# Attention prologue of a one-core layer: product of query weights first, context rotated in place on VectorE, maxima in two pairs of banks

### Which function is being tuned?

```python
x = x + _L0_xattn_ref(_layernorm(x), ctx_512, ...)      # the stage whose prologue is changed
x = x + _L0_attn_ref(_layernorm(x), ...)
x = x + _L0_ffn_ref(_layernorm(x), ...)

# _L0_xattn_ref: H, K, D_C, D_CQ, R = 16, 128, 128, 384, 64
q_hk = (hidden_q @ Wq.T).reshape(b, s, H, K)
q_big = einsum('bshk,hkq->bshq', q_hk, w_kc_q)
kv_rope = kv_c * cos[None] + _rotate_half(kv_c) * sin[None]
q_r = einsum('bshq,hqr->bhsr', q_big, W_qr)
k_r = einsum('bld,hdr->bhlr', kv_rope, W_kr)
attn = softmax(einsum('bhsr,bhlr->bhsl', q_r, k_r))
ctx_c = einsum('bhsl,bld->bhsd', attn, kv_rope)
ctx_lat = einsum('bhsd,hkd->bshk', ctx_c, w_kc_kv)
out = ctx_lat.reshape(b, s, H * K) @ Wo.T
```

### What does the change do?

Queries are made by head pair. `b` multiplies the two heads' `w_kc_q` and `W_qr` as before; `a` multiplies `Wq` by that (two pieces of four products with 64 columns); `q` multiplies the result, both heads side by side, with the normalised `x` (four products with 256 columns). A query tile then holds both heads in its 128 partitions, and the copies out of PSUM go once per pair. Of the query pieces of pairs 1 to 3, one pair's stand between two quarters of the rotation; of the rest, after five, one piece follows each step of keys or maxima.

The rotation writes over the context itself, VectorE alone does its two products with the sine and the product with the cosine, and GpSimd makes the low values of the context (`vx`) and of the key weights. The first pair's keys use one bank (`psO[1]`) rather than two, and its maxima alternate between `psM` and `psS[0]`. The context's quarters are loaded ahead of the weights, and the constants but the identity last.

```diff
-W_PAIR = DC * 2 * K + (CQ // P) * 2 * K + (CQ // P) * 2 * R
+W_PAIR = 2 * D + (CQ // P) * 2 * K + (CQ // P) * 2 * R
 def before_loop():
-    (per head: four hk, b, e of the head before; PER_ROPE = 7 between quarters, PER_STEP = 2 per step)
+    order, pieces = b(0) + a(0) + [("rope", 0)], []
+    for n in range(1, NPAIR):
+        part = b(n) + q(n - 1) + a(n)
+        if n < 4:
+            order += part + [("rope", n)]
+        else:
+            pieces += part
+    pieces += q(NPAIR - 1)
...
+    order, pieces = order + pieces[:STEPS_AFTER], pieces[STEPS_AFTER:]     # STEPS_AFTER = 5
+    for piece in pieces:
+        order += ([steps.pop(0)] if steps else []) + [piece]
+    return order + steps + [("t", 0)]
...
+        def maxima_bank(q, m):
+            return psS[0] if isinstance(q, int) and q == 0 and m % 2 else psM
 @block.sync
-            load_pair(0); load_pair(1); load_context(0); load_context(1); load_pair(2); load_context(2); load_context(3)
-            sp.dma_start(wkr_in, a["w_kr"]).then_inc(ld_wkr, 16)
+            for n in range(4):
+                load_context(n)
+                if n == 1:
+                    sp.dma_start(wkr_in, a["w_kr"]).then_inc(ld_wkr, 16)
+                if n < 3:
+                    load_pair(n)
...
-                    sp.dma_start(q1[:, j, :], q1_all[...]).then_inc(q_copied[j], 16)
-                    sp.dma_start(q2[0:R, j, :], q2_all[0:R, ...]).then_inc(q_copied[j], 16)
+                    for to, of in ((q1[0:R], q_hi), (q1[R:2 * R], q_hi), (q2[0:R], q_lo)):
+                        sp.dma_start(to[:, j, :], of[src, bass.ds(q, 1), :]...).then_inc(q_copied[j], 16)
+            sp.wait_ge(vlo_done, 4)
+            sp.wait_ge(krT_done, 4)
             copy_keys(0)
 @block.gpsimd
-            for n in range(4):
-                (two products of a quarter of the context with the sine)
+            nc.gpsimd.tensor_tensor(wkr_lo, wkr_in, wkr_hi, ALU.subtract).then_inc(wkr_split, 1)
...
             pool.wait_ge(kr_done, 4)
+            for n in range(4):
+                t = slice(8 * n, 8 * n + 8)
+                pool.wait_ge(vhi_done, n + 1)
+                nc.gpsimd.tensor_tensor(vx[:, t, K + 1:VW], ctx_in[:, t, :], vx[:, t, 0:K], ALU.subtract).then_inc(vlo_done, 1)
 @block.vector
             def rope_rows(n):
-                wait(dve, vhi_done, n - 1)
-                wait(dve, krT_done, n - 1)
-                link(nc.vector.tensor_tensor(kr[:, n % 2], ctx_in[:, t, :], cos, ALU.mult))
-                dve.wait_ge(rot_done, 2 * n + 2)
-                nc.vector.tensor_tensor(kr[:, n % 2], kr[:, n % 2], kr2[:, n % 2], ALU.add).then_inc(kr_done, 1)
+                for half in range(2):
+                    nc.vector.tensor_tensor(turned[:, :, o], ctx_in[:, t, i], sin, ALU.mult).then_inc(rot_done, 1)
+                dve.wait_ge(rot_done, 2 * n + 2)
+                link(nc.vector.tensor_tensor(ctx_in[:, t, :], ctx_in[:, t, :], cos, ALU.mult))
+                nc.vector.tensor_tensor(ctx_in[:, t, :], ctx_in[:, t, :], turned, ALU.add).then_inc(kr_done, 1)
...
             def rope_low(n):
-                nc.vector.tensor_tensor(vx[:, t, K + 1:VW], kr[:, n % 2], vx[:, t, 0:K], ALU.subtract).then_inc(vlo_done, 1)
                 (kt_lo as before)
 @block.tensor
+                if what == "b":
+                    for j in range(2):
+                        for c in range(3):
+                            last = mm(psF[0][:, R * j:R * j + R], wk[:, c, K * j:K * j + K], wr[:, c, R * j:R * j + R], start=c == 0, stop=c == 2)
+                elif what == "a":
+                    pe.wait_ge(b_copied, n + 1)
+                    for c in range(DC):
+                        o = P * c + R * i
+                        last = mm(psO[0][:, o:o + R], wq[:, i, P * c:P * c + P], b_sb[:, n % 2, R * i:R * i + R], start=True, stop=True)
+                else:
+                    pe.wait_ge(a_copied, n + 1)
+                    last = mm(psF[1][:, 0:T], a_sb[:, n % 2, P * i:P * i + P], xnT[:, i, :], start=i == 0, stop=i == DC - 1)
...
             def keys(q, c):
-                bank = psE[c % 2] if first else psO[1]
-                wait(pe, s_kfree, q * CHUNKS + c - (1 if first else 0))
+                wait(pe, s_kfree, q * CHUNKS + c)
...
             def maximum(q, m):
-                wait(pe, s_mfree, q * MAXIMA + m)
+                wait(pe, s_mfree, q * MAXIMA + m - (1 if isinstance(q, int) and q == 0 else 0))
```

More of the change, by code:

```diff
@@ L77, in before_loop, with b, a, q @@
 def before_loop():
[L78 to L83, removed]
+    def b(n):
+        return [("b", n)]
+    def a(n):
+        return [("a", n, j) for j in range(2)]
+    def q(n):
+        return [("q", n, c) for c in range(DC)]
+    order, pieces = b(0) + a(0) + [("rope", 0)], []
[6 more added lines that the diff above has]
+    pieces += q(NPAIR - 1)
     steps = [("k", 0)]
@@ L87, in before_loop @@
         steps += [("m", TT * c + st) for st in range(TT)]
-    steps.append(("t", 0))
-    order, pieces = pieces[:ROPE_AFTER], pieces[ROPE_AFTER:]
-    for n in range(4):
[L91 to L103, removed]
+    order, pieces = order + pieces[:STEPS_AFTER], pieces[STEPS_AFTER:]
+    for piece in pieces:
+        order += ([steps.pop(0)] if steps else []) + [piece]
+    return order + steps + [("t", 0)]
+STEPS_AFTER = 5
 BEFORE = before_loop()
@@ L156, in layer @@
         kt_lo = cut(L // 2).bitcast(BF16)
-        stage_at = top[0]
         k_hi = cut(L // 2).bitcast(BF16)
@@ L167, in layer @@
         q_at = top[0]
-        q1_all = cut(H * T // 2).bitcast(BF16).rearrange("p (h s) -> p h s", h=H)
-        q2_all = cut(H * T // 2).bitcast(BF16).rearrange("p (h s) -> p h s", h=H)
+        q_hi = cut(NPAIR * T // 2).bitcast(BF16).rearrange("p (n s) -> p n s", n=NPAIR)
+        q_lo = cut(NPAIR * T // 2).bitcast(BF16).rearrange("p (n s) -> p n s", n=NPAIR)
+        b_sb = cut(2 * P).rearrange("p (b r) -> p b r", b=2)
+        a_sb = cut(2 * D).rearrange("p (b n) -> p b n", b=2)
+        cut(2048 - 2 * P - 2 * D)
         r_at = top[0]
@@ L181, in layer @@
         wkr_now = cut(128).bitcast(BF16).rearrange("p (b n) -> p b n", b=2)
-        q_max = cut(256).bitcast(BF16).rearrange("p (j s) -> p j s", j=2)
+        q_max = cut(128).bitcast(BF16)
+        cut(128)
         q1 = cut(256).bitcast(BF16).rearrange("p (j s) -> p j s", j=2)
@@ L267, in layer @@
         ones_done, wkr_split = sem("ones_done"), sem("wkr_split")
-        b_mm, b_copied, qhk_mm, qhk_copied, q_mm, qhi_done, qlo_done = (
-            sem(n) for n in ("b_mm", "b_copied", "qhk_mm", "qhk_copied", "q_mm", "qhi_done", "qlo_done"))
+        b_mm, b_copied, a_mm, a_copied, q_mm, qhi_done, qlo_done = (
+            sem(n) for n in ("b_mm", "b_copied", "a_mm", "a_copied", "q_mm", "qhi_done", "qlo_done"))
         s_scores, s_phi, s_pf, s_plo, s_pv, s_out = (
@@ L305, in _ @@
             sp.dma_start(x, a["x"].rearrange("a (s p) d -> p (a s) d", p=P)).then_inc(ld_x, 16)
-            sp.dma_start(const, a["const"]).then_inc(ld_const, 16)
+            sp.dma_start(const[:, 0:C_MASK], a["const"][:, 0:C_MASK]).then_inc(ld_const, 16)
             def load_pair(n):
                 if n >= PAIR_BUFS:
-                    sp.wait_ge(b_mm, 2 * (n - PAIR_BUFS + 1))
+                    sp.wait_ge(a_mm, n - PAIR_BUFS + 1)
                 sp.dma_start(w_pair[:, n % PAIR_BUFS, :], a["w_pair"][n]).then_inc(ld_pair[n % PAIR_BUFS], 16)
@@ L338, in copy_keys @@
                         sp.dma_start(k2[0:R, j, c], k_hi[src, c]).then_inc(k_copied[j][half], 16)
[L339 to L342, removed]
+                    for to, of in ((q1[0:R], q_hi), (q1[R:2 * R], q_hi), (q2[0:R], q_lo)):
+                        sp.dma_start(to[:, j, :], of[src, bass.ds(q, 1), :].rearrange("p a s -> p (a s)")).then_inc(q_copied[j], 16)
+            sp.wait_ge(qhi_done, 1)
+            sp.wait_ge(qlo_done, 1)
+            sp.wait_ge(vlo_done, 4)
+            sp.wait_ge(krT_done, 4)
             copy_keys(0)
-            sp.wait_ge(qhi_done, H)
-            sp.wait_ge(qlo_done, H)
+            sp.wait_ge(qhi_done, NPAIR)
+            sp.wait_ge(qlo_done, NPAIR)
             sp.dma_start(w_a, a["w_a"]).then_inc(ld_wa, 16)
@@ L394, in _ @@
         def _(pool):
[L395 to L405, removed]
+            pool.wait_ge(wkr_split, 1)
+            nc.gpsimd.tensor_tensor(wkr_lo, wkr_in, wkr_hi, ALU.subtract).then_inc(wkr_split, 1)
+            pool.wait_ge(wkr_split, 2)
             def bring(q):
                 wait_apart(pool, s_mmm, q * MAXIMA, pool_passed)
-                h = q * 2
-                nc.gpsimd.tensor_copy(q_max, q1_all[:, bass.ds(h, 2), :]).then_inc(qmax_copied, 1)
+                nc.gpsimd.tensor_copy(q_max, q_hi[:, bass.ds(q, 1), :].rearrange("p a s -> p (a s)")).then_inc(qmax_copied, 1)
                 nc.gpsimd.tensor_copy(wkr_now[:, 0, :], wkr_hi[:, bass.ds(q * P, P)]).then_inc(qmax_copied, 1)
```

(144 more changed lines are left out.)

19 lines of the change are left out of this document (4 added, 15 removed).

### What did one profiled run look like?

The page is one execution under the profiler, slowest core; times in us unless marked ns, Lnnn a source line. Parts: engine busy times, 40 slices in busy tenths (PEclk is TensorE's granted clock), DMA queues, the critical chain, the costliest instruction groups (busy, mean ns, idle before and its releaser), DMA issues.

```text
span 731.0 us, 14846 instructions
## 1 busy us (share of the span) xinstructions
PE 643.4 (88%) x5860; PEld 454.7 (62%) x5860; DVE 446.8 (61%) x581; ACT 382.1 (52%) x564; POOL 48.8 (7%) x72
## 2 busy tenths in 40 slices
PE   5699899899899898898898898898978988899447
PEld 4666577676676676776676776796546875642112
DVE  2977688698698688688688688453134854300001
ACT  2543576676675676676675775783125863110000
POOL 2430000000000000000000000000001310000000
PEclk9999999999999999999999999999998997999868
DMA  9902795224224224224224224205983051289991
GB/s 359 419 35 44 148 356 109 50 46 92 49 43 91 48 43 91 48 43 91 48 43 91 48 47 88 49 2 199 420 345 145 1 186 74 87 345 421 418 416 67
DMA packets 25106, 105.04 MB, mean 144 GB/s; under 512 B 3696, under 2 KB 6896, under 8 KB 19184
## 3 DMA queue, kind: packets, MB, share of 16 engines
q1 hardware_dynamic: 25072, 104.57, 44.3%
HBM read 77.29 MB, written 0.52 MB: 106 GB/s over the span
## 4 chain that ended last, share of the span: by engine, by line
PE 61%; DVE 17%; issue 8%; ACT 6%; DMA 4%; SPq 3%; POOL 1%; DVEq 0%; ACTq 0%
PE psO L985 7%; PE psO L993 6%; DVE arena L693 6%; PE psO L986 5%; PE psS L973 5%; PE psS L972 5%; PE psM L945 5%; DVE arena L711 5%; PE psO L1057 4%; DMA arena<-w_exp 3%; SPq L360 3%; PE psS L1199 3%; PE psO L909 2%; PE psO L931 2%; PE psO L933 2%
## 5 line engine op out<-in xcount | busy, mean ns | idle before, releaser
L711 DVE TENSOR_TENSOR arena<-arena 128x1024 bf16<-128x1024 f32 x128 | 156.7, 1224 | 79.8 <-ACT arena L513 78.1
L511 ACT ACTIVATE arena<-psS 128x1024 bf16<-128x1024 f32 x128 | 131.2, 1025 | 113.2 <-PE psS L973 112.9
L693 DVE TENSOR_REDUCE arena<-psM 128x2 f32<-128x1024 f32 x128 | 155.9, 1218 | 14.8 <-PE psM L945 14.8
L985 PE MATMUL psO<-arena 128*128 128x129 bf16 x1024 | 133.4, 220 | 7.6 <-ACT arena L504 7.2
L986 PE MATMUL psO<-arena 128*128 128x128 bf16 x1024 | 132.5, 220 | 0.0
L513 ACT ACTIVATE arena<-psS 128x1024 f32<-128x1024 f32 x128 | 130.6, 1021 | 0.0
L972 PE MATMUL psS<-arena 128*128 128x256 bf16 x512 | 120.8, 273 | 0.8 <-ACT arena L497 0.8
L973 PE MATMUL psS<-arena 65*128 65x256 bf16 x512 | 120.8, 273 | 0.0
L985 PEld LDWEIGHTS psO<-arena 128*128 128x128 bf16 x1024 | 98.0, 98 | 30.3 <-issue 20.7
L986 PEld LDWEIGHTS psO<-arena 128*128 128x128 bf16 x1024 | 99.4, 97 | 0.4
L993 PE MATMUL psO<-arena 128*128 128x129 bf16 x1024 | 79.4, 220 | 8.8 <-DVE arena L711 8.4
(11 more groups left out here) (188 smaller groups left out, 738.9 us busy)
## 6 DMA issues: line engine op xcount, KB each, us to landing
arena<-w_exp SPq DMA_DIRECT2D x32, 1024.0 KB, 16.4
arena<-arena SPq DMA_DIRECT2D x96, 256.0 KB, 3.7
arena<-w_exp SPq DMA_DIRECT2D x32, 512.0 KB, 17.4
arena<-w_pair SPq DMA_DIRECT2D x8, 1088.0 KB, 16.9
arena<-w_o SPq DMA_DIRECT2D x1, 4096.0 KB, 20.4
arena<-ctx SPq DMA_DIRECT2D x4, 512.0 KB, 13.6
arena<-rope SPq DMA_DIRECT2D x4, 512.0 KB, 14.5
arena<-w_shared_in SPq DMA_DIRECT2D x1, 2048.0 KB, 8.3
```

Of the source, the lines that this page charges most:

```text
L511: nc.scalar.activation(p_hi[:, s % 2, :], psS[s % 2][:, :], ACT.Exp).then_inc(s_phi, 1)
L693: nc.vector.reduce_max(maxes[:, :, st, c], psM[:, :].rearrange("p (j n) -> p j n", j=2), AX.X).then_inc(s_mfree, 1)
L711: nc.vector.tensor_tensor(p_lo[:, s % 2, :], p_f[:, s % 2, :], p_hi[:, s % 2, :], ALU.subtract).then_inc(s_plo, 1)
L985: mm(psC[:, st, :], ph, vx[:, GROUP * g + i, 0:CW], start=g == 0 and i == 0 and st == 0, stop=False, skip_group_check=True)
```

### What were the times without the change?

| what | value |
|---|---|
| time, median of 3 runs | 735.45 us (735.08 to 735.92) |
| the profiled execution: its own time | 732.78 us |
| its span, mean granted TensorE clock | 731.0 us, 0.974 |
| TensorE busy | 643.4 us (88%) |
| VectorE busy | 446.8 us (61%) |
| ScalarE busy | 382.1 us (52%) |
| GpSimd busy | 48.8 us (7%) |

### Faster or slower?

New time over old: 0.9867, so faster.

The kernel after the change takes 726.5 us (median of 4 runs, 723.35 to 728.81) beside 735.68 us before (735.08 to 738.35). The medians differ by 9.2 us. The ratio is 0.9867, with a 95% interval of 0.9828 to 0.9907, which is 9.8 us less, between 7 and 13.

The account below looks back on a forecast made before the run. TensorE's work was taken to bound the prologue's second half. The bias copy moves from 84.1 to about 71.5 us, at best 12.5 us sooner, less 1.5 us for waits: 735.45 - 11 = 724.5 us, 8 in 10 between 720.5 and 729.5.

Parts of the forecast that it names:

- TensorE's saving of 9.2 us, "all on the path": Prologue: queries cost TensorE 46.2 us for 16 heads before, 37.0 us for eight pairs after, all of it shortening the path.
- The keys begin at about 36.5 us: First half of the prologue: with the context loaded first, the first pair's keys begin at about 36.5 us.
- The second pair of banks takes away the wait of each maximum: Prologue behind the first keys: no maximum waits for the one before; last maximum at about 70 us, bias copy about 71.5.
- The rotation "a few us sooner": Early prologue: sine products add about 5.6 us to VectorE, low values leave it, and keys begin a few us sooner.
- GpSimd's low values: Prologue: four low values of the context take about 3.1 us each and end before the key copies need them.
- The rival, 5.8 us per chunk of keys: First keys: single bank waits cost over 5.8 us per chunk, not 4; prologue ends about 86.5, kernel 738 us; slower 0.06.
- The 1.5 us for waits and query copies: End of prologue: 1.5 us taken off the gain for waits between small pieces and query copies landing before the first scores.

### Why was the prediction right, and where a part of it was wrong?

**The outcome.** 724.5 us was forecast and 726.5 us measured, inside the range. The main cause of the gain is that TensorE has less to do while it makes the first pair's keys and maxima, together with the second pair of banks, without which this is lost. TensorE was the full engine in that stretch before (37.7 of 39.6 us busy) and after (31.5 of 33.1), and the stretch became 6.3 us shorter. With removed work put back in kind (20 products, 16 of them in this stretch) and everything else of the change kept, the kernel took 734.2 us against 735.3 us of the kernel before in the same runs, and the stretch grew by 7.3 us for 6.9 us of products. With the work taken away and the second pair of banks taken back, it took 734.95 us against 735.2.

That the forecast came within 2 us was in part luck. The keys began 5.9 us later than forecast; the stretch from there to the bias copy took 33.3 us where 35 were forecast, and the query copies cost 0.2 us of the 1.5 us set aside for them and for waits. Together the first scores could start at 75.9 us rather than at 73, 2.9 us late.

**TensorE's saving of 9.2 us, "all on the path".** The mechanism was right and the size somewhat too large: at the fast rate `b`, `a` and `q` of a pair took 1.29, 1.73 and 1.78 us, forecast as 1.22, 1.63 and 1.78. Eight pairs make 38.4 us, 7.8 us less than the 46.2 us of before, rather than 9.2. Nor was all of it on the path: behind the first keys TensorE had 6.2 us less to do and the stretch was 6.3 us shorter, but ahead of them only 2.0 us came in, for the reason that the next point gives.

**"The keys begin at about 36.5 us."** This step failed: they began at 42.4 us. The sum costed every TensorE product at the fast rate. In the kernel before the slow phase ended at 13.5 us, after 3.55 us of eight wide passes (256 columns); after the change the narrower passes of `b`, `a` and the transposes (64 and 128 columns) came first, and the slow phase lasted until 25.5 us. The work of 11.2 to 25.5 us took 14.0 us and takes 7.0 at the fast rate, so 7 us were lost, against 1.8 us before. With four otherwise useless wide products put ahead of the first weights the kernel took 722.9 us, and its keys began 3.5 us sooner even after paying for them: the slow phase can be shortened, and it is what delayed the keys. By the Trainium skill (TensorE: Matmul & The Clock Gate, Part 1) the array starts at half its clock and activity releases it; the durations here, 1.9 to 2.2 times those of later, agree with that, while the profile's granted clock reads 1.00 for this phase too. The Trainium skill also says there that the point of release differs between runs, and two kernels here whose code is the same up to that point bear this out: `q` of the first pair took 3.52 us in one execution and 1.78 us in the other, and the second one's keys began 2.4 us sooner. No row read for the prediction showed how long the slow phase would last with these products in front.

**"The second pair of banks takes away the wait of each maximum."** Right, and far more weighty than it was made. With one pair of banks and the reduced work the kernel took 734.95 us, none of the gain left: the pieces between two maxima are now single ones of about 0.4 to 1.5 us, mostly less than the 1.22 us of a reduction, TensorE waited 5.9 us for reductions, and its granted clock fell to 0.50 near the end, which made `a` and `q` there 2.7 us longer. The waits of the kernel before, 0.8 us in this stretch with two pieces between maxima, did not show this. With the work put back the same undoing lengthened the stretch by 2.8 us only, and not by 9.0. The order of the pieces and the banks belong together.

**The rotation "a few us sooner".** With rotation and loads as they were the kernel took 728.9 us, 2.4 us more than with the new ones, and its first keys came 2.6 us later. VectorE's own rotation took 1.3 + 1.2 + 1.2 us a quarter and never held TensorE, which the slow phase had made late. GpSimd's low values took 2.07 us a quarter, not 3.1, and ended at 44.0 us, well ahead of the first key copies.

**The rival, 5.8 us per chunk of keys.** This way to 738 us, in which a single key bank makes each chunk wait for ScalarE and VectorE, did not happen: eight chunks with all pieces took 33.1 us, 4.1 us each, forecast about 4. TensorE waited for the single key bank once, 0.6 us between the first two chunks; later the pieces in between covered ScalarE's and VectorE's parts.

**The 1.5 us for waits and query copies.** TensorE stood idle for 1.6 us of the stretch. The copies landed at 75.90 us and the bias copy ended at 75.74 us, so the copies cost at most 0.2 us so far; the next gain in this stretch would meet them at once.

**What stays open.** The profiled execution after was 2.8 us slower than that of before from the last exponential on, a part of the program that the change leaves alone. No experiment isolated this; the runs of the changed kernel differ by up to 5.5 us. What made the slow phase end in one execution earlier than in another is open too, and the single key bank and the order of the pieces were not undone by themselves.

### What carries over to other kernels?

When the full engine has less work, look at what stood between two users of the same bank: the work that goes was also the cover of a wait. Remove work and add the second buffer together, and judge neither alone. Cost the first products of a kernel at the rate that its first products show, and look at which kind of product comes first: a few wide products in a wait that exists anyway can be worth more than they cost. Here four such products delayed the first weights' products by 2.3 us and brought the keys 3.5 us forward.

### What did the runs show of the hardware?

TensorE ran its float32 products at about half the later rate until 25.5 us in the changed kernel and until 13.5 us in the kernel before, while the profile's granted clock reads 1.00 for both stretches. The durations show this rate and the clock column doesn't. In the run with one pair of banks, though, the column shows a later fall, to 0.50, after seven waits of up to 1.2 us between 51 and 78 us, and the durations double with it.

With GpSimd out of the rotation, VectorE's float32 product and sum over 128x1024 took 1226 and 1224 ns; with GpSimd making the sine products beside it they took 1372 and 1644 ns on average. Within the kernel before, the sum took 2.06 and 2.07 us in the two quarters where GpSimd was at work and 1.23 and 1.22 us in the two behind its last product. The Trainium skill (GPSIMD Engine Reference, Specifications) says that GpSimd shares its interfaces to SBUF with VectorE, with contention when a VectorE instruction has two inputs there; these rows agree. VectorE's subtraction with one input in PSUM took its usual 1.22 to 1.23 us beside GpSimd's low values.
